# Window attention on one core: three rotating PSUM banks for the transposed scores, one for the small products, and two copies moved to GpSimd

## The chip, the cores and the metric

The kernel runs on one core of a Trainium2 chip. The metric is device time in microseconds of one launch. Names of engines in the profile: PE is TensorE (matmuls; PEld its weight loads), DVE is VectorE, ACT is ScalarE, POOL is GpSimd, SP is SyncE, which issues most DMAs. A q behind an engine's name (SPq, ACTq) is its instruction queue issuing a DMA.

## What is computed

The input x is 16 images of 64 channels and 56 x 56 pixels. A first layer is routed window attention: layer norm over channels, a projection to queries, keys and values, 49 windows of 8 x 8 pixels, for every window the 4 windows with the largest product of window means, then softmax attention of 8 heads over the 256 keys of these windows, plus a 3 x 3 depthwise convolution of the values, an output projection and a residual. A second layer is a spectral filter (FFT convolutions with 16 filters) on the normalised tokens. Cut from the reference:

```python
qkv = xw @ qkv_w + qkv_b
logits = qd * SCALE @ jnp.swapaxes(kd, -1, -2)        # window means
topk_logit, r_idx = jax.lax.top_k(logits, TOPK)
kv_sel = kv_pix[jnp.arange(N)[:, None, None], r_idx]
attn = jnp.einsum('npqhd,npkhd->nphqk', qh * SCALE, kh)
attn = jax.nn.softmax(attn, axis=-1)
out = jnp.einsum('nphqk,npkhd->npqhd', attn, vh).reshape(N, P2, w2, DIM)
out = out + lepe                                       # depthwise 3 x 3 of v
out = out @ wo_w + wo_b
...
x = x + _L0_conv_ref(_ln_c(x), ...)
t = t + _L0_ffn_ref(_ln_t(t), ...)
```

## The kernel before

Two functions make the program: `attention`, which ends near 2,900 us of the span, and `mixer`, the spectral layer, which the change leaves alone.

`attention` works on 8 **pairs** of images (`duos`), the two images of a pair in the two halves of the 128 partitions. A prologue prepares the first pair. Then `body` runs once for each pair d. It has 14 **slots** u: slot u attends for image u // 7 and its window row u % 7. A slot has 7 **steps** w, one for each window. While pair d is attended, the same steps prepare pair d + 1: slots 0 to 7 make its queries, keys and values row by row (`fresh`: slots 0 to 6 start a row; `behind`: slots 1 to 7 finish it), and slots 7 to 13 run its convolution (`conv`). The last pair has nothing to prepare. Every engine has its program written out in this order; it waits on semaphores (`hold`) and never reorders. So each engine's position in the slot and step decides who waits for whom.

One step for the window with number i of a pair, per engine:
- PE: `scores_t` (8 matmuls: keys by queries, the transposed scores, two PSUM banks, L1202), `scores` for the window 11 ahead (`LEAD`) in two halves of two matmuls (L1184), and between the two halves `weighted` for the window before (values by probabilities, L1221). The first halves and second halves lie in PSUM banks 0 and 1.
- DVE: `row_max` for each half of `scores` (L937). The maxima of a slot are split into bf16 terms by POOL (`split_max`), turned by PE (`transpose_max`), copied out by DVE (`copy_max`) at step 4 (`TURN`) and laid by a DMA under the queries of the next slot, so that `scores_t` delivers scores with the maximum taken off.
- ACT: the exponential of the transposed scores (L778, one instruction of 1,024 columns from two banks), and half of the gathers of values (`gather_v`, L701).
- POOL: the gathers of keys for the window two slots ahead (`gather_k`, L539), which may begin when `scores_t` of the step is done, and the other half of the values (L552).

Transposed scores lie in two alternating pairs of banks, 2 and 3, 4 and 5. Bank 6 takes the output of `weighted`. Bank 7 (`misc`) takes six kinds of small products in turn: queries, keys, values, the convolution's projection, and mean and variance of the second layer norm (`mean2`, `variance2`), and at slot 8 the window sums and `logits`. The other small products, `mean` and `variance` of the first layer norm, `values_t` (the values by pixel, in two parts), `project` (the output projection) and the turned maxima, have no bank of their own: each takes bank n % 2 of the scores between two uses, n being the window 11 ahead. The order of the halves makes room for that: the first half of window n uses the bank that the second half of window n - 1 has used.

The three bf16 terms of a query or key row are made in a chain: `first_q` (ACT, from bank 7), `rest_q` (DVE, the remainder in f32), `second_q` (ACT, L663, remainder to bf16), `third_q` (DVE), and the same for keys (L672). SP then stores them with 12 DMAs (`store_q`, `store_k`), and after them, in slot 7, it loads the value rows for the convolution (`load_vh`). `tap` is one of the nine multiply-adds of the convolution on DVE (the first L923, the others L926), placed by the table `TAPS_AT`: two counts for each step, for the place after the first row maximum and after the second. `project_conv` (L1150) and `add_conv` (L932) follow. `normalise` (L954) scales the output of a slot by the sums, `project` (L1157) projects it, `add` (L963) adds it to the residual. A new row of x for `mean` is loaded by SP (`load_x`) into a tile that the convolution uses as well, so the first row of a pair waits for the last `project_conv`.

## Time and profile before

| | us |
|---|---|
| median of 3 runs | 3727.08 |
| lowest and highest | 3723.25, 3728.59 |
| the profiled execution, whole | 3719.64 |
| its span, first to last instruction | 3717.8 |
| attention, first exponential to last | 335.3 to 2897.1 |

The profile is of one execution. A row of the timeline gives the start, the length, the engine, the line, what is written from what, and in brackets the idle time of the engine ahead of it with what ended it. A row of the stretches gives its start and end, its length, the busy time of PE, PEld, DVE, ACT and POOL with their instructions in brackets, the mean granted TensorE clock as a share of 2.4 GHz, the DMA engines' busy share and GB/s. Matmul ends are modelled, so the starts of matmuls are the safer numbers.

### The profile page before, as it was taken

The page shows a single profiled execution, that of the slowest core. Times are in us where ns is not written, and L with a number is a line of the kernel's source. Part 1 is how long each engine was busy: PE and PEld are TensorE (multiplying, and loading weights), DVE is VectorE, ACT ScalarE, POOL GpSimd, SP SyncE. Part 2 cuts the span into 40 slices and gives each one's busy share as a digit, 9 for nine tenths or more (in the row PEclk, how much of TensorE's full clock was granted, in tenths as well). Part 3 has the DMA queues.
Part 4 walks back from the last instruction along what each step waited for, and adds up shares of the span by engine and source line. Part 5 has one row for each costly group of instructions (what it writes and reads, how often), then busy time and mean ns, then how long its engine had stood idle before and what let it go on. Part 6 is the DMA issues. An engine that isn't in the chain of part 4 may idle for free. (4 is left out here: it accounts for less than half of the span.)

```text
span 3717.8 us, 143329 instructions
## 1 busy us (share of the span) xinstructions
PE 2779.8 (75%) x47952; PEld 1800.6 (48%) x47952; DVE 2238.8 (60%) x3629; ACT 1800.6 (48%) x3516; POOL 1539.1 (41%) x5280
## 2 busy tenths in 40 slices
PE   4505877887787788778778877877777367999955
PEld 1202544554454455445445544544445126777745
DVE  3235678667767866876686677668665253344422
ACT  2202755675575567557556755765555222333300
POOL 1012556556655655665565566556654000000000
PEclk9999999998999999999899999999999677899977
DMA  2341554454465446445544644554421586799889
GB/s 73 102 97 47 158 132 107 123 153 113 101 156 132 105 121 157 115 98 153 130 104 115 158 111 109 147 139 103 93 54 37 78 246 151 154 190 182 175 216 289
DMA packets 828723, 485.57 MB, mean 131 GB/s; under 512 B 570951, under 2 KB 807880, under 8 KB 822888
## 3 DMA queue, kind: packets, MB, share of 16 engines
q1 hardware_dynamic: 765392, 410.37, 45.5%
q10 hardware_dynamic: 62720, 67.46, 7.2%
q8 instruction: 335, 5.49, 0.6%
q14 instruction: 276, 2.26, 0.2%
HBM read 264.44 MB, written 209.19 MB: 127 GB/s over the span
## 5 line engine op out<-in xcount | busy, mean ns | idle before, releaser
L937 DVE TENSOR_REDUCE Mx<-ps 128x2 f32<-128x512 f32 x1568 | 1079.2, 689 | 482.0 <-PE ps L1184 461.3
L778 ACT ACTIVATE Pr<-ps 128x1024 f32<-128x1024 f32 x784 | 802.1, 1023 | 876.4 <-PE ps L1202 859.4
L539 POOL COPY Ksel<-Kexp 96x128 int32 x3136 | 897.2, 324 | 595.1 <-PE ps L1202 466.4
L1184 PE MATMUL ps<-Ksel,Qbd 96*128 96x256 bf16 x3136 | 620.4, 281 | 294.5 <-DVE Mx L937 243.1
L1221 PE MATMUL ps<-Pr,Vsel 128*9 128x64 f32 x25088 | 517.2, 223 | 77.3 <-issue 29.6
L1184 PEld LDWEIGHTS ps<-Ksel,Qbd 96*128 96x128 bf16 x3136 | 221.1, 98 | 704.0 <-issue 666.9
L1221 PEld LDWEIGHTS ps<-Pr,Vsel 128*9 128x9 f32 x25088 | 386.5, 92 | 274.9 <-issue 272.3
L1202 PE MATMUL ps<-Qbd,Ksel 99*128 99x128 bf16 x6272 | 494.1, 223 | 5.1 <-DMA Qbd<-MT 3.3
L1202 PEld LDWEIGHTS ps<-Qbd,Ksel 99*128 99x128 bf16 x6272 | 427.9, 99 | 58.1 <-issue 35.7
L552 POOL COPY Vsel<-Vpx 64x72 f32 x1568 | 432.8, 303 | 43.7 <-issue 38.1
L926 DVE SCALAR_TENSOR_TENSOR XT<-VH,taps,XT 128x448 f32<-128x448 f32 x448 | 338.6, 756 | 8.2
L701 ACT ACTIVATE Vsel<-Vpx 64x72 f32 x1568 | 321.8, 251 | 42.1 <-DMA Vpx<-v_dram 21.9
L1157 PE MATMUL ps<-O,woh 128*64 128x448 f32 x448 | 206.5, 586 | 25.0 <-DVE O L954 24.9
L559 POOL CAST Mb<-Mx 128x28 bf16<-128x28 f32 x112 | 28.6, 255 | 458.4 <-DVE Mx L937 458.4
L1150 PE MATMUL ps<-XT,wo 128*128 128x448 f32 x112 | 67.9, 694 | 140.5 <-DVE XT L926 140.3
L1883 PE MATMUL mps<-Vh,Mbd 35*64 35x128 f32 x4096 | 147.1, 302 | 16.3 <-issue 9.2
L709 ACT ACTIVATE O<-ps 128x512 f32<-128x512 f32 x224 | 121.6, 543 | 68.2 <-PE ps L1221 65.3
L963 DVE TENSOR_TENSOR XP<-XP,ps 64x448 f32<-64x448 f32 x112 | 69.3, 619 | 135.1 <-PE ps L1157 115.4
L1883 PEld LDWEIGHTS mps<-Vh,Mbd 35*64 35x64 f32 x4096 | 134.5, 152 | 27.0 <-issue 27.0
L1768 DVE COPY Gs<-mps 128x512 f32<-128x512 f32 x128 | 88.6, 692 | 75.5 <-PE mps L1883 75.5
L2008 PE MATMUL mps<-E,Y 128*128 128x98 f32 x512 | 79.2, 332 | 70.3 <-DMA Y<-y_dram 70.3
L1901 PE MATMUL mps<-Fw,Sin 128*64 128x128 f32 x1024 | 122.8, 284 | 10.4 <-DVE Gs L1768 9.4
(168 smaller groups left out, 3320.8 us busy)
## 6 DMA issues: line engine op xcount, KB each, us to landing
q_dram<-Pq SPq DMA_DIRECT2D x336, 112.0 KB
k_dram<-Pk SPq DMA_DIRECT2D x336, 112.0 KB, 2.2
Kexp<-k_dram ACTq DMA_DIRECT2D x112, 336.0 KB, 4.2
Qbd<-q_dram SPq DMA_DIRECT2D x224, 168.0 KB, 3.6
Vpx<-v_dram ACTq DMA_DIRECT2D x224, 126.0 KB, 3.3
s_dram<-S SPq DMA_DIRECT2D x8, 2048.0 KB, 13.6
Sin<-s_dram SPq DMA_DIRECT2D x64, 256.0 KB
z_dram<-Zs SPq DMA_DIRECT2D x128, 128.0 KB, 2.3
```

Of the source, the lines that this page charges most:

```text
L539: nc.gpsimd.tensor_copy(dst[:, w, :, k, :], src[:, :, bass.ds(win[k] * (PX // 2), PX // 2)])\
L552: nc.gpsimd.tensor_copy(Vsel[par][half, w, k // 2], Vpx[b][half, bass.ds(win[k], 1)])\
L701: nc.scalar.activation(Vsel[par][half, w, k // 2], Vpx[b][half, bass.ds(win[k], 1)], ACT.Copy).then_inc(v_gathered, 1)
L778: nc.scalar.activation(Pr[k][:].rearrange("q c p h x -> q (c p h x)"), ps[:, ST0 + 2 * k:ST0 + 2 * k + 2, :].rearrange("q a b -> q (a b)") ...
L926: nc.vector.scalar_tensor_tensor(out=out, in0=src, scalar=taps[:, k:k + 1], in1=out, op0=ALU.mult, op1=ALU.add).then_inc(tap_done, 1)
L937: nc.vector.tensor_reduce(Mx[u % 2][:, 2 * half:2 * half + 2, w], ps[:, half, :].rearrange("q (p k) -> q p k", p=2), AX.X, ALU.max).then_i ...
L1157: last_mm = mm(side[bank][C * m:C * m + C, :], woh[:, a, :], O[par][:, :, a, :], start=(a == 0), stop=(a == 1))
L1184: last = mm(ps[:, half, (p % 2) * KEYS:(p % 2) * KEYS + KEYS], query(g, w, p, QROWS), Ksel[g % 2][0:QROWS, w, p, :, :].rearrange("r k x -> ...
L1202: last = mm(ps[:, ST0 + 2 * k + c, p * 128:p * 128 + 128], Ksel[u % 2][0:SROWS, w, p, 2 * c:2 * c + 2, :].rearrange("r k x -> r (k x)"), q ...
L1221: last = mm(ps[32 * j:32 * j + HD + 1, OB, col + 64 * a:col + 64 * a + 64], Vsel[u % 2][:, w, c, h, :], Pr[k][:, c, h // 2, h % 2, :], sta ...
L1883: last = mm(ps[C * h:C * h + C, (2 * n + r) % 4, 128 * e:128 * e + 128], Mbd[rows, n, e, :], Vh[rows, :, h, :], start=True, stop=True)
L1901: mm(ps[0:C, bank, col:col + 128], Sin[:, k, b * C:b * C + C], Fw[:, k, 0:2 * NB], start=True, stop=True)
```

## The change

1. **Three rotating banks.** The transposed scores of a step are two half steps of 512 columns. Half step number s uses bank 2 + s % 3. Semaphores count half steps: PE waits for each, ACT takes the exponential of each by itself.
2. **A bank for the small products.** Bank 5 (`side`) takes `mean`, `variance`, both `values_t` and `project`, each after the one before it has been read (`empty2`). They move to other places in the step. Only the turned maxima still use a score bank, bank 0.
3. **The halves of `scores` come in one order**, first 0, then 1 (`halves`), but for the step in which the maxima are turned, where 1 comes first.
4. **`second_q` and `second_k` of the main loop go from ACT to POOL**, at the start of steps 2 and 5.
5. On DVE, `centre`, `add`, `normalise`, `rest_q`, `rest_k`, `invert` change places around the row maxima, and the first tap goes from step 0 to step 1. On ACT, `keep_vt` and `keep_v` come ahead of the exponential, and `log_var` goes from step 3 to step 4.

```diff
-TAPS_AT = [(0, 1), (0, 1), (0, 1), (1, 1), (0, 1), (1, 1), (1, 0)]
+TURNED = (TURN + LEAD) % NWIN
+TAPS_AT = [(0, 0), (1, 1), (0, 1), (1, 1), (0, 1), (1, 1), (1, 0)]
...
-        ST0, OB, MISC = 2, 6, 7
+        ST0, ST_BANKS, SIDE_BANK, OB, MISC = 2, 3, 5, 6, 7
-        side = [ps[:, b, 0:ROW] for b in range(2)]
+        side = ps[:, SIDE_BANK, 0:ROW]
...
         def place(n, half):
-            return n * 2 + (half == n % 2) + 1
+            return n * 2 + (half ^ (n % NWIN == TURNED)) + 1
+        def halves(aw):
+            return (1, 0) if aw == TURNED else (0, 1)
...
+            def second_q(t):
+                hold(pool, "pool", q_res, t + 1)
+                nc.gpsimd.tensor_copy(Pq[t % NWIN % 2][:, 1, :], Rq[:, :]).then_inc(q_part1, 1)
...
+                    if w == 2 and 1 <= u <= NWIN and not last:
+                        second_q(e * NWIN + u - 1)
+                    if w == 5 and 1 <= u <= NWIN and not last:
+                        second_k(e, u - 1)
...
+                    if w == 3 and behind:
+                        keep_vt(lag, 0, SIDE_BANK)
+                    if w == 4 and behind:
+                        keep_v(lag)
+                    if w == 5 and behind:
+                        keep_vt(lag, 1, SIDE_BANK)
...
-                    nc.scalar.activation(Pr[k][:].rearrange("q c p h x -> q (c p h x)"),
-                                         ps[:, ST0 + 2 * k:ST0 + 2 * k + 2, :].rearrange("q a b -> q (a b)"),
-                                         ACT.Exp, scale=SCALE).then_inc(exp_done, 1)
+                    for c in range(2):
+                        step = (g * NWIN + w) * 2 + c
+                        hold(act, "act", st_ready, step + 1)
+                        nc.scalar.activation(Pr[k][:, c].rearrange("q p h x -> q (p h x)"),
+                                             ps[:, ST0 + step % ST_BANKS, :],
+                                             ACT.Exp, scale=SCALE).then_inc(exp_done, 1)
...
-                hold(pe, "pe", exp_done, g * NWIN + w - 1)
                 for c in range(2):
+                    step = (g * NWIN + w) * 2 + c
+                    hold(pe, "pe", exp_done, step - ST_BANKS + 1)
...
+                    if w == 2 and g >= 2:
+                        project(g - 2, (u - 2) % UNITS, *empty2)
+                        empty2 = (proj_added, g - 1)
                     if more:
-                        scores(n, 1 - bank)
+                        scores(n, halves(aw)[0])
...
+                    if w == 0 and fresh:
+                        mean(t, side, *empty2)
...
                     if more:
-                        if turned is not None:
-                            hold(pe, "pe", *turned)
-                        scores(n, bank)
+                        if w == TURN:
+                            hold(pe, "pe", mt_copied, g + 2)
+                        scores(n, halves(aw)[1])
+                    if w == 2 and behind:
+                        values_t(lag, 0, SIDE_BANK, *empty2)
+                    if w == 3 and fresh:
+                        variance(t, side, *empty2)
+                    if w == 4 and behind:
+                        values_t(lag, 1, SIDE_BANK, *empty2)
```

**PE around step 2 of a slot that makes queries and keys.** The rows run from the end of step 1 (keys) into step 3; `O,woh` is `project`, `wv,Xn` is `values_t`, `Sq,ones` is `variance`, `9x64 x16` is `weighted`, `128x128 x8` is `scores_t`, `128x256 x2` is half of `scores`. Before:

```order
L1118 MATMUL ps<-Xn,wk 128x448
L1184 MATMUL ps<-Ksel,Qbd 128x256 x2
L1202 MATMUL ps<-Qbd,Ksel 128x128 x8
L1157 MATMUL ps<-O,woh 64x448 x2
L1184 MATMUL ps<-Ksel,Qbd 128x256 x2
L1221 MATMUL ps<-Pr,Vsel 9x64 x16
L1184 MATMUL ps<-Ksel,Qbd 128x256 x2
L1202 MATMUL ps<-Qbd,Ksel 128x128 x8
L1109 MATMUL ps<-Sq,ones 128x448
```

And the same place after the change:

```order
L1135 MATMUL ps<-Xn,wk 128x448
L1201 MATMUL ps<-Ksel,Qbd 128x256 x2
L1219 MATMUL ps<-Qbd,Ksel 128x128 x8
L1174 MATMUL ps<-O,woh 64x448 x2
L1201 MATMUL ps<-Ksel,Qbd 128x256 x2
L1238 MATMUL ps<-Pr,Vsel 9x64 x16
L1201 MATMUL ps<-Ksel,Qbd 128x256 x2
L1146 MATMUL ps<-wv,Xn 64x2x64 x4
L1219 MATMUL ps<-Qbd,Ksel 128x128 x8
```

The first part of `values_t` has come from step 1 to the end of step 2, behind the second half of the scores, and `variance` has left the start of step 3.

**DVE at the start of slot 8.** `XC<-ps,wob,XC` is `add_conv`, `Mx<-ps` a row maximum, `XT<-VH,taps` the first tap, `qw` and `kw` the window means that PE's `logits` wait for, `O<-O,Rb` is `normalise`. Before:

```order
L932 SCALAR_TENSOR_TENSOR XC<-ps,wob,XC 128x448
L937 TENSOR_REDUCE Mx<-ps 128x2 x2
L923 TENSOR_SCALAR XT<-VH,taps 128x448
L897 TENSOR_SCALAR qw<-ps,bq 128x49
L898 TENSOR_SCALAR kw<-ps,bk 128x49
L937 TENSOR_REDUCE Mx<-ps 128x2
L954 TENSOR_TENSOR O<-O,Rb 128x896
```

And after the change:

```order
L949 SCALAR_TENSOR_TENSOR XC<-ps,wob,XC 128x448
L954 TENSOR_REDUCE Mx<-ps 128x2 x2
L971 TENSOR_TENSOR O<-O,Rb 128x896
L914 TENSOR_SCALAR qw<-ps,bq 128x49
L915 TENSOR_SCALAR kw<-ps,bk 128x49
L954 TENSOR_REDUCE Mx<-ps 128x2
L940 TENSOR_SCALAR XT<-VH,taps 128x448
```

The first tap, which needs the value rows from memory, now stands behind `normalise`, the window means and one row maximum more.

## Rows read from the trace of the kernel before

**Rows 1.** The page's first line.

```profile
span 3717.8 us, 143329 instructions
```

**Rows 2.** Stretches: slots 0, 1, 2-6, 7, 8, 9-13 of pair 4; 2-7 of the last.

```profile
1311.50:1337.40 25.90, 20.02 (x325) 12.05 (x325) 13.93 (x23) 14.09 (x29) 12.93 (x48) 0.93 0.43 105
1337.40:1363.30 25.90, 22.32 (x345) 13.43 (x343) 17.48 (x29) 17.45 (x34) 14.16 (x51) 1.00 0.46 111
1363.30:1475.10 111.80, 98.95 (x1683) 61.99 (x1681) 76.18 (x127) 81.16 (x162) 62.61 (x235) 1.00 0.60 153
1475.10:1498.10 23.00, 19.00 (x340) 12.13 (x344) 19.74 (x34) 14.44 (x29) 13.74 (x46) 1.00 0.64 178
1498.10:1526.60 28.50, 18.54 (x332) 11.33 (x335) 18.12 (x38) 11.06 (x24) 13.27 (x46) 0.88 0.42 103
1526.60:1637.10 110.50, 84.50 (x1593) 51.68 (x1586) 96.30 (x150) 61.03 (x126) 75.47 (x235) 0.98 0.44 105
2668.70:2781.90 113.20, 85.59 (x1878) 56.16 (x1878) 69.66 (x109) 66.71 (x139) 63.34 (x276) 1.00 0.29 60
```

**Rows 3.** Who waited for whom: total us, times, longest us.

```profile
PE ps L1184 <- DVE Mx L937: 243.1, 439, 1.5
```

**Rows 4.** Timeline of PE, one ordinary step in the last pair.

```profile
2743.11 0.39 PE L1184 MATMUL ps<-Ksel,Qbd 96*128 96x256 bf16 x2
2743.34 0.61 PE L1202 MATMUL ps<-Qbd,Ksel 99*128 99x128 bf16 x8
2744.49 0.38 PE L1184 MATMUL ps<-Ksel,Qbd 96*128 96x256 bf16 x2 [0.54 <-DVE Mx L937]
2744.94 0.64 PE L1221 MATMUL ps<-Pr,Vsel 128*9 128x64 f32 x32
2745.51 0.39 PE L1184 MATMUL ps<-Ksel,Qbd 96*128 96x256 bf16 x2
```

**Rows 5.** Timeline of DVE, the row maximum inside that step.

```profile
2743.65 0.69 DVE L937 TENSOR_REDUCE Mx<-ps 128x2 f32<-128x512 f32 x1 [0.34 <-PE ps L1184]
```

**Rows 6.** Timeline of ACT, the exponential of that step.

```profile
2744.17 1.02 ACT L778 ACTIVATE Pr<-ps 128x1024 f32<-128x1024 f32 x1 [0.94 <-PE ps L1202]
```

**Rows 7.** Timeline of PE, fourth pair, slot 4: `values_t`; scores behind `project`.

```profile
1409.79 1.09 PE L1129 MATMUL ps<-wv,Xn 128*64 128x128 f32 x8
...
1416.26 0.38 PE L1184 MATMUL ps<-Ksel,Qbd 96*128 96x256 bf16 x2 [0.29 <-DVE XP L963]
```

**Rows 8.** Timeline of DVE, slot 11's end: `add_conv` behind the last row maximum.

```profile
1591.18 0.68 DVE L932 SCALAR_TENSOR_TENSOR XC<-ps,wob,XC 128x448 f32<-128x448 f32 x1 [0.80 <-PE ps L1150]
```

**Rows 9.** Timeline of DVE in slot 8.

```profile
1505.69 0.45 DVE L923 TENSOR_SCALAR XT<-VH,taps 128x448 f32<-128x448 f32 x1 [5.33 <-DMA VH<-vimg_dram]
```

**Rows 10.** Timeline of PE in slot 8.

```profile
1506.65 0.37 PE L1144 MATMUL ps<-kw,qw 64*49 64x49 f32 x2 [4.90 <-DVE kw L898]
```

**Rows 11.** Timeline of PE in slot 0.

```profile
1313.98 1.67 PE L1104 MATMUL ps<-XT,ones 128*128 128x448 f32 x2 [2.67 <-DMA XT<-in_x]
```

**Rows 12.** Groups by line and shape: count, busy us, mean ns, idle before.

```profile
L709 ACT ACTIVATE O<-ps 128x512 f32<-128x512 f32 x112 | 66.9, 597 | 16.2 <-PE ps L1221 14.0 <-issue 0.6
L663 ACT ACTIVATE Pq<-Rq 128x448 bf16<-128x448 f32 x56 | 32.3, 577 | 7.8 <-DVE Rq L875 6.7
L539 POOL COPY Ksel<-Kexp 96x128 int32 x3136 | 897.2, 324 | 595.1 <-PE ps L1202 466.4 <-issue 83.1 <-DMA Kexp<-k_dram 38.5
L523 POOL TENSOR_TENSOR Sq<-Cen 128x448 f32<-128x448 f32 x56 | 52.2, 932 | 179.5 <-DVE Cen L857 179.5
L954 DVE TENSOR_TENSOR O<-O,Rb 128x896 f32<-128x896 f32 x112 | 122.0, 1089 | 3.7 <-DMA Rb<-rsums_dram 3.7
L963 DVE TENSOR_TENSOR XP<-XP,ps 64x448 f32<-64x448 f32 x112 | 69.3, 619 | 135.1 <-PE ps L1157 115.4 <-DMA XP<-xp_dram 18.5 <-issue 0.9
```

**Rows 13.** One line's instructions: count, shortest, median and longest ns.

```profile
L926 DVE SCALAR_TENSOR_TENSOR XT<-VH,taps,XT x448: 576/678/1850, 214.6 to 2625.1; 128x448 f32<-128x448 f32 x150
```

More of the change, by code:

```diff
@@ L764, in slot @@
                         inv_std2(load[0] * NWIN + load[1])
-                    if w == 2 and behind:
-                        first_k(e, u - 1)
                     if not (last and u == UNITS - 1):
@@ L939, in row_max, with copy_max @@
                                         AX.X, ALU.max).then_inc(max_done, 1)
-            def copy_max(g, bank):
+            def copy_max(g):
                 hold(dve, "dve", mt_ready, g + 1)
@@ L954, in normalise, with add @@
                 nc.vector.tensor_tensor(flat, flat, Rb[:, :], ALU.mult).then_inc(on_ready, 1)
-            def add(d, u, g, bank):
+            def add(d, u, g):
                 m, i = u // NWIN, u % NWIN
@@ L1000, in _ @@
             for n in range(LEAD):
-                for half in (1 - n % 2, n % 2):
+                for half in halves(n % NWIN):
                     row_max(n, n // NWIN, n % NWIN, half)
-            copy_max(0, LEAD % 2)
+            copy_max(0)
             def slot(d, u, first, last):
@@ L1023, in slot @@
                         add_conv(ct - 1)
-                    if w == 0 and fresh:
-                        centre(t, side[n % 2])
-                    if w == 2 and g >= 2:
-                        add(d if u > 1 else d - 1, (u - 2) % UNITS, g - 2, n % 2)
+                    if w == 0 and behind:
+                        rest_q(lag)
+                    if w == 3 and behind:
+                        rest_k(e, u - 1)
                     if w == TURN and not (last and u == UNITS - 1):
-                        copy_max(g + 1, n % 2)
+                        copy_max(g + 1)
                     if w == 6 and fresh:
@@ L1036, in slot @@
                     if more:
[L1037 to L1041 removed]
+                        row_max(n, au, aw, halves(aw)[0])
+                    if w == 0 and fresh:
+                        centre(t, side)
                     if w == 1 and before is not None:
                         scale2(before[0] * NWIN + before[1])
[L1044 to L1045 removed]
+                    if w == 2 and g >= 2:
+                        add(d if u > 1 else d - 1, (u - 2) % UNITS, g - 2)
                     if w == 6 and behind:
@@ L1053, in slot @@
                     if more:
-                        row_max(n, au, aw, n % 2)
+                        row_max(n, au, aw, halves(aw)[1])
+                    if w == 0 and g >= 2:
+                        normalise(g - 2, u % 2)
+                    if w == 2 and prev:
+                        invert(g - 1)
                     if w == 3 and behind:
                         third_q(lag)
-                    if w == 2 and prev:
-                        invert(g - 1)
                     if conv and TAPS_AT[w][1]:
@@ L1150, in project_conv, with project @@
                 mm(misc, wo[:, :], Lp[:, :], start=True, stop=True).then_inc(conv_ready, 1)
-            def project(g, u, bank, s, value):
+            def project(g, u, s, value):
                 m, par = u // NWIN, u % 2
@@ L1176, in scores @@
                 g, w = n // NWIN, n % NWIN
-                if half != n % 2:
+                if half == halves(w)[0]:
                     hold(pe, "pe", k_gathered, n * TOPK + TOPK)
@@ L1247, in _ @@
             for n in range(LEAD):
-                for half in (1 - n % 2, n % 2):
+                for half in halves(n % NWIN):
                     scores(n, half)
-            transpose_max(0, LEAD - 1, LEAD % 2)
+            transpose_max(0, LEAD - 1)
             def slot(d, u, first, last):
@@ L1317, in slot @@
                         empty = (vs_ready, lag + 1)
-                    if w == (4 if behind else 3) and load is not None:
-                        late_t = load[0] * NWIN + load[1]
-                        mean2(late_t, load[1], load[0] * UNITS + NWIN + load[1], *empty)
-                        empty = (cen2_ready, late_t + 1)
                     if w == 5 and load is not None and not behind:
```

99 lines of the change are left out of this document (43 added, 56 removed).

## The prediction

> **What bounds the kernel now.** I read the stretches first, then the waits, then the timeline of one slot of each kind. The profiled execution took 3719.6 us, its span 3717.8 [rows 1]; the median of the runs is 7.4 above the execution, so I sum against 3719.6 and add 7.4 at the end.
>
> The stretches [rows 2] show three regimes, and none is saturated. In slots 2 to 6 PE is busy 98.95 of 111.8 us, so 19.8 of 22.4 a slot, and DVE 15.2. In slots 9 to 13 DVE is busy 96.3 of 110.5, so 19.3 of 22.1, and PE 16.9. In the last pair, which prepares nothing, a slot takes 113.2 / 6 = 18.9 with PE at 14.3 and no engine above that: here a loop sets the pace. Slots 0, 1 and 8 are longer than their neighbours, 25.9, 25.9 and 28.5.
>
> The loop is seen in one ordinary step of the last pair [rows 4, 5]. The second half of the scores starts at 2743.11, its row maximum at 2743.65 (0.54 later), takes 0.69, and 0.15 after its end, at 2744.49, PE starts the next window's first half, which uses the same bank; PE had waited 0.54. Then `weighted` starts after 0.45 and the second half after another 0.57: 1.38 + 1.02 = 2.40 us a step, 1.86 without the wait. Over the program PE waits 243.1 us in 439 places for row maxima [rows 3].
>
> **Part 1: the halves in one order.** A half's bank is now asked for a whole step after its row maximum was asked for, so the wait of 0.54 has some 1.86 us of other work over it. Only the step in which the maxima are turned, and the one behind it, keep the short distance: at step 4 half 1 comes first right after the half 1 of step 3, at step 5 half 0 right after the half 0 of step 4. So 5 of 7 steps lose the wait.
> In the last pair a slot loses 5 x 0.54 = 2.7 and the wait behind `project`, which no longer stands between two uses of a score bank (0.29 in the like place of another slot [rows 7]) and finds `normalise` done earlier, for which I add 0.2: 3.2 us in all. The first two slots and the end have other work, so I count 12 of 14: **38 us**.
>
> **Part 2: the slots bound by PE (2 to 6, 35 of them).** PE idles 2.57 a slot. With a wait goes a drain too: two matmuls count 0.38 as busy where the next one waits, but the next one starts 0.23 after them where nothing waits [rows 4], so some 5 waits give back 0.75 more. Against this, bank 5 makes new waits, since each product there waits until the one before it is read:
> - `project`, then `add`, then `values_t` at the end of step 2. DVE takes the row maximum ahead of `add`: 0.54 + 0.69 + 0.62 [rows 12] + 0.15, less about 0.1 by which DVE's instructions overlap, is 1.9 after the scores start; PE arrives there after 0.45 + 0.57 + 0.23 [rows 4] = 1.25. Wait 0.65 (was 0.29).
> - `log_var`, now behind the exponentials of step 4, then the second `values_t`. An exponential starts 0.83 after `scores_t` starts [rows 4, 6], so a half about 0.6 after; two halves and `log_var` of about 0.6 each ([rows 12], 512 columns from PSUM in 0.597) and 0.15 make 2.55; PE arrives after 0.61 + 0.38 + 0.57 + 0.23 [rows 4], 1.8, and the small turn. Wait 0.65.
> - `scale` stands behind the second row maximum of step 5 and ahead of `queries`: 0.54 + 0.69 + about 0.6 (half the columns of `normalise`'s 1.089 [rows 12]) + 0.15 against 0.23 + 0.61 + 0.38 + 0.57. Wait 0.2 to 0.4, I take 0.3.
> - the two short distances of part 1, one of them behind other products: 0.4.
>
> Gain 2.57 + 0.75 - 2.0 = 1.3 a slot, **46 us**. Slot 1 is the same with the second layer norm in it, and its POOL square stays on the path: 1.3 x 7 = **9**.
>
> **Part 3: the slots bound by DVE (9 to 13, 35 of them).** DVE does the same work, and idles 2.84. `add_conv` still waits 0.80 for the last tap's projection [rows 8]; with the turn and a place at the slot's start I leave 1.65. Gain 1.2 a slot, **42 us**. Slot 7 idles 3.26 on DVE and has the two POOL copies beside its taps: I leave 2.0, gain 1.3 x 7 = **9**.
>
> **Part 4: slot 8.** DVE waits 5.33 at the first tap for the value rows [rows 9], and PE waits 4.90 at `logits` [rows 10] because the window means stand behind that tap. The load is issued by SP behind twelve stores, which do not move against `copy_max`. The tap moves behind `normalise` (1.09), the window means (about 0.4) and one row maximum (0.69): 2.2 later; but DVE gets there about 1.0 sooner by the waits that it loses, so I leave a wait of 4.1. The means come ahead of the tap, so `logits` no longer waits. DVE's work is 18.1 [rows 2]; 18.1 + 4.1 + 1.7 for what part 3 leaves = 23.9 against 28.5: 4.6 x 7 = **32 us**.
>
> **Part 5: slot 0.** PE waits 2.67 at `mean` for a row of x [rows 11]. Now half of the scores and `weighted` stand ahead, 0.38 + 0.57, so 1.7 are left. Five waits for row maxima go, 2.7; I take off 0.4 for new ones: 3.2 x 7 = **22 us**. The granted clock is 0.93 here and 0.88 in slot 8 [rows 2]; I count nothing for it.
>
> **Edits that I cost at nothing.** Two exponentials of 512 columns take 2 x 0.597 where one took 1.02: 0.17 x 784 = 133 us of ACT work more, less 98 copies of 0.577 [rows 12] that leave it, 57. ACT is busy 81.2 of 111.8 at its fullest [rows 2], which hides it; uncovered it would cost 76. The copies on POOL: the trace has none of this shape. 128 columns take 0.324, 448 columns from two inputs 0.932 [rows 12]; I take 0.6, a little nearer to the first, which also reads one input. `third_q` and `third_k` come more than a step later, and POOL is busy 62.6 of 111.8, so 98 x 0.6 = 59 us are hidden, unless they stretch DVE (below). Three banks in place of four: PE now needs the first exponential of the step before, in place of the last of two steps before. It starts about 0.6 after `scores_t` and ends by 1.2, and a step has at least 1.86. Nothing. SP's queue keeps its order.
>
> Sum: 38 + 46 + 9 + 42 + 9 + 32 + 22 = 198. 3719.6 - 198 + 7.4 = **3529**, rounded to 3530.
>
> **The rivals.**
> *The waits on bank 5 are hidden* because DVE and ACT run ahead. For it: DVE is busy 15.2 of 22.4 there. Then the 2.0 a slot of part 2 come back in 42 slots, 84 us: 3446.
> *The waits only change their name.* In slots 1 to 7 bank 5 makes products wait in one row, which may cost PE what the row maxima did: parts 2 and slot 7 give nothing (64 less), and DVE in slots 9 to 13 keeps half its gain (21 less): 3615. For it: PE's waits there were already spread over several engines' evictions.
> *POOL's copies stretch DVE.* The taps take 576 ns at best, 678 in the median and up to 1850 [rows 13]; something holds them up, and POOL's copies run all the time beside them. If each of the 98 copies held DVE up by its whole 0.6 on the path, 59 us come back: 3589. Against it: DVE is the bound in slot 7 alone of the seven, which gives 8. The Trainium skill says in "SBUF — State Buffer", Who interferes with whom, that a VectorE instruction with two SBUF inputs contends with a GpSimd instruction that reads SBUF, the loser blocked for the whole instruction; the spread of the taps agrees (1850 against 576 ns), and by the rule `third_q`, `third_k` and the taps are those that can be hit.
> *The exponentials queue behind evictions, and the kernel is slower.* At steps 3, 4 and 5 of slots 1 to 7 ACT now takes `keep_vt` or `keep_v` before the exponential, and both wait for a product on PE that itself waits. If each such head costs the slot its whole wait of 0.65 and a `values_t` of 1.09 [rows 7], 1.74, then 3 x 49 x 1.74 = 256 go against the 198: 3785. It decides from 198 / 147 = 1.35 us for each head. Against it: PE needs these exponentials a step later, at `weighted`.
>
> **How the numbers follow.** Forecast 0.45, hidden waits 0.16, renamed waits 0.20, stretched DVE 0.08, slower 0.08, nothing that shows 0.03. About 0.2% is what a measurement of this kernel can tell from no change. Faster 0.89, same 0.03, slower 0.08. The range 3430 to 3640 takes in the first four cases with the bounds above; outside are the slower case, no change, and the edges of the second and third.
>
> **What the profile after would show.** Right: PE's waits for row maxima fall from 243 to under 90, a step in the last pair near 1.9, its slots near 15.7, slots 2 to 6 near 21.1 with waits of PE for `add` and `log_var` about 0.6 each, slots 9 to 13 near 20.9 with DVE over 90% busy, slot 8 near 24 with the wait for the value rows still about 4 and none at `logits`. Wrong: waits of PE for exponentials, of DVE for POOL's copies, or taps that grow.

## The result and the profile after

The changed kernel takes 3572.49 us in the median of 4 runs (3561.54 to 3586.22), the kernel before, run beside it, 3725.16 (3721.75 to 3728.59). The ratio is 0.9592, 95% interval 0.9557 to 0.9627: 153 us faster. The forecast was 3530, a gain of 198, with a range of 3430 to 3640: the time is in the range, and a quarter of the gain did not come. The profiled execution is the longest of the four, 3586.22 us, 133 less than the one profiled before.

The stretches of the new kernel, which answer to [rows 2]: slots 0, 1, 2 to 6, 7, 8 and 9 to 13 of the fourth pair, then slots 2 to 7 of the last.

```profile
1263.40:1291.10 27.70, 21.72 (x327) 13.59 (x324) 14.53 (x23) 14.39 (x36) 13.50 (x48) 0.82 0.43 104
1291.10:1316.30 25.20, 21.92 (x375) 13.74 (x375) 19.01 (x30) 16.53 (x41) 15.71 (x53) 1.00 0.49 115
1316.30:1425.50 109.20, 95.93 (x1653) 60.60 (x1651) 77.85 (x125) 76.19 (x185) 69.89 (x243) 1.00 0.61 155
1425.50:1449.10 23.60, 19.11 (x332) 12.16 (x332) 19.84 (x35) 13.70 (x36) 16.03 (x48) 0.95 0.68 185
1449.10:1475.60 26.50, 21.42 (x326) 13.72 (x324) 18.08 (x38) 11.51 (x30) 14.70 (x46) 0.69 0.43 108
1475.60:1579.30 103.70, 82.77 (x1599) 51.59 (x1598) 92.16 (x150) 63.38 (x160) 74.58 (x235) 0.99 0.47 110
2558.50:2656.60 98.10, 84.06 (x1845) 56.72 (x1843) 66.64 (x108) 68.79 (x181) 65.57 (x267) 0.97 0.34 69
```

Slots 2 to 7 of the last pair went from 113.2 to 98.1 and slots 9 to 13 from 110.5 to 103.7. Slots 2 to 6, the longest term of the forecast, gave only 111.8 to 109.2. Slot 0 is longer in this pair than before, 27.7 against 25.9, at a granted clock of 0.82, and slot 8 stands at 0.69.

One pair is not enough for slots that vary by 2 us, so the lengths below are averages over the second to seventh pair, each from the first exponential of a slot to that of the next:

| slots | before | after | forecast, all pairs | came, all pairs |
|---|---|---|---|---|
| last pair, whole | 269.6 | 240.2 | 38 | 29 |
| 2 to 6, together | 112.06 | 109.33 | 46 | 19 |
| 1 | 25.91 | 24.88 | 9 | 7 |
| 9 to 13, together | 110.73 | 106.18 | 42 | 32 |
| 7 | 23.94 | 22.81 | 9 | 8 |
| 8 | 29.71 | 26.58 | 32 | 22 |
| 0 | 26.08 | 25.19 | 22 | 12 |

The last column is the difference times 7, but for the last pair, which comes once, and for slot 0, where the first pair alone went from 23.9 to 17.3 and the six others give 0.89 each. Its sum is 129 of the 133 us between the two executions. So the parts fall short by 69 us in these two executions, where the medians fall short by 45; to which slots the other 24 belong is not shown by one profile, but for slots 9 to 13 (below).

The waits of PE after (total us, times, longest us), the first of them to be set beside [rows 3]:

```profile
PE ps L1201 <- DVE Mx L954: 69.7, 135, 1.4
PE ps L1209 <- POOL Mb L578: 39.6, 47, 3.2
PE ps L1146 <- DVE XP L980: 31.8, 48, 0.9
PE ps L1139 <- DVE Rk L901: 25.2, 22, 2.1
PE ps L1238 <- ACT O L726: 22.0, 36, 0.8
PE ps L1146 <- ACT Rs L657: 17.7, 41, 0.4
```

The wait for row maxima fell from 243.1 to 69.7 us (the forecast said under 90). The third row is `values_t` behind `add`, and the last `values_t` behind `log_var`: both were forecast, with 0.65 each. The second, fourth and fifth were not forecast. They are seen in one slot of the fourth pair, slot 3, in PE's timeline:

```profile
1345.68 1.06 PE L1146 MATMUL ps<-wv,Xn 128*64 128x128 f32 x8 [0.62 <-DVE XP L980]
...
1349.07 0.99 PE L1139 MATMUL ps<-Xn,wv 128*128 128x448 f32 x2 [0.99 <-DVE Rk L901]
...
1353.14 0.84 PE L1146 MATMUL ps<-wv,Xn 128*64 128x128 f32 x6 [0.44 <-ACT Rs L657]
...
1355.35 0.63 PE L1238 MATMUL ps<-Pr,Vsel 128*9 128x64 f32 x32 [0.60 <-ACT O L726]
...
1357.83 0.99 PE L1131 MATMUL ps<-Xn,wq 128*128 128x448 f32 x2 [0.28 <-DVE Xn L880]
```

`values` (L1139) waits 0.99 for `rest_k`, and `weighted` of step 4 waits 0.60 for the copy of the output, `copy_o`. DVE's timeline says why the first is late:

```profile
1348.09 0.33 DVE L966 RECIPROCAL rsums<-sums 128x28 f32<-128x28 f32 x1 [1.95 <-DMA sums<-O]
1348.34 0.58 DVE L901 SCALAR_TENSOR_TENSOR Rk<-ps,bk,Pk 128x448 f32<-128x448 f32 x1
```

`rest_k` now stands behind `invert` (the reciprocal), and that waits 1.95 us for a DMA that has nothing to do with keys. And ACT's, of the second:

```profile
1352.36 0.64 ACT L657 ACTIVATE Rs<-ps,eps 128x448 f32<-128x448 f32 x1
1353.12 0.58 ACT L661 ACTIVATE Rs<-Rs 128x448 f32<-128x448 f32 x1
1353.72 0.41 ACT L718 ACTIVATE Vsel<-Vpx 64x72 f32 x2
1354.16 0.60 ACT L726 ACTIVATE O<-ps 128x512 f32<-128x512 f32 x1
```

With `log_var` and `inv_std` moved to step 4, `copy_o` comes 1.2 us later in a step in which PE needs the bank that it clears.

The ordinary step of the last pair, to be set beside [rows 4]:

```profile
2607.35 0.63 PE L1238 MATMUL ps<-Pr,Vsel 128*9 128x64 f32 x32
2607.92 0.39 PE L1201 MATMUL ps<-Ksel,Qbd 96*128 96x256 bf16 x2
2608.22 0.61 PE L1219 MATMUL ps<-Qbd,Ksel 99*128 99x128 bf16 x8
2608.76 0.38 PE L1201 MATMUL ps<-Ksel,Qbd 96*128 96x256 bf16 x2
2609.22 0.63 PE L1238 MATMUL ps<-Pr,Vsel 128*9 128x64 f32 x32
```

From one `weighted` to the next it is 1.87 us, where it was 2.40, and no wait is left in it.

### The profile page after: what moved, and what is told of

Same layout as the page of the kernel before. It is cut to its first block and busy times, and to the rows that moved or that the text cites. A ratio compares the mean times of both kernels' runs of the same rounds, so it can differ in the third digit from the quotient of the medians.

```text
span 3584.4 us, 145374 instructions
## 1 busy us (share of the span) xinstructions
PE 2746.3 (77%) x47952; PEld 1799.2 (50%) x47952; DVE 2243.0 (63%) x3629; ACT 1778.7 (50%) x4202; POOL 1616.6 (45%) x5378
## 5 line engine op out<-in xcount | busy, mean ns | idle before, releaser
L544 POOL COPY Ksel<-Kexp 96x128 int32 x3136 | 925.4, 333 | 464.4 <-PE ps L1219 340.3
L803 ACT ACTIVATE Pr<-ps 128x512 f32<-128x512 f32 x1568 | 850.4, 594 | 537.5 <-PE ps L1219 514.2
L1201 PE MATMUL ps<-Ksel,Qbd 96*128 96x256 bf16 x3136 | 633.7, 285 | 80.8 <-DVE Mx L954 69.7
L1238 PE MATMUL ps<-Pr,Vsel 128*9 128x64 f32 x25088 | 524.6, 226 | 84.8 <-ACT Pr L803 22.1
L1219 PE MATMUL ps<-Qbd,Ksel 99*128 99x128 bf16 x6272 | 505.3, 225 | 6.0 <-DMA Qbd<-MT 3.3
L1201 PEld LDWEIGHTS ps<-Ksel,Qbd 96*128 96x128 bf16 x3136 | 231.6, 100 | 378.3 <-issue 329.8
L1146 PE MATMUL ps<-wv,Xn 128*64 128x128 f32 x784 | 117.4, 295 | 63.0 <-DVE XP L980 31.8
L704 ACT ACTIVATE Vt<-ps 64x512 f32<-64x512 f32 x112 | 59.7, 533 | 204.7 <-PE ps L1146 204.7
L528 POOL TENSOR_TENSOR Sq<-Cen 128x448 f32<-128x448 f32 x56 | 52.2, 932 | 230.1 <-DVE Cen L874 230.1
L971 DVE TENSOR_TENSOR O<-O,Rb 128x896 f32<-128x896 f32 x112 | 147.9, 1320 | 4.4 <-DMA Rb<-rsums_dram 4.4
```

Of the source, the lines that this page charges most:

```text
L544: nc.gpsimd.tensor_copy(dst[:, w, :, k, :], src[:, :, bass.ds(win[k] * (PX // 2), PX // 2)])\
L803: nc.scalar.activation(Pr[k][:, c].rearrange("q p h x -> q (p h x)"), ps[:, ST0 + step % ST_BANKS, :], ACT.Exp, scale=SCALE).then_inc(exp_ ...
L971: nc.vector.tensor_tensor(flat, flat, Rb[:, :], ALU.mult).then_inc(on_ready, 1)
L1201: last = mm(ps[:, half, (p % 2) * KEYS:(p % 2) * KEYS + KEYS], query(g, w, p, QROWS), Ksel[g % 2][0:QROWS, w, p, :, :].rearrange("r k x -> ...
L1219: last = mm(ps[:, ST0 + step % ST_BANKS, p * 128:p * 128 + 128], Ksel[u % 2][0:SROWS, w, p, 2 * c:2 * c + 2, :].rearrange("r k x -> r (k x)"),
L1238: last = mm(ps[32 * j:32 * j + HD + 1, OB, col + 64 * a:col + 64 * a + 64], Vsel[u % 2][:, w, c, h, :], Pr[k][:, c, h // 2, h % 2, :], sta ...
```

## The experiments

All edits are to the changed kernel, whose ratio is 0.9592 (0.9557 to 0.9627).

**Which part carries the gain: the order of the halves undone.**

```diff
-            return n * 2 + (half ^ (n % NWIN == TURNED)) + 1
+            return n * 2 + (half == n % 2) + 1
...
-            return (1, 0) if aw == TURNED else (0, 1)
+            return (1 - n % 2, n % 2)
...
-                        transpose_max(g + 1, held)
+                        transpose_max(g + 1, held, n % 2)
```

> The changed kernel with the halves of the scores again in alternating order (the half that came second comes first in the next step), and the turned maxima in the bank of that step; three score banks, side bank, copies on POOL stay. Part 1 of the prediction: each step of the last pair has its wait of 0.54 for the row maximum again, 5 steps a slot, so slots of 16.3 become about 18.7, and PE's waits for row maxima rise from 70 to over 200 us. Theory 1 (the order carries the gain in all slots): nearly all of the 153 comes back, about 3700. Theory 2 (outside the last pair the side bank carries it, since the products no longer stand between two uses of a score bank, and PE or DVE hide the short waits): only the last pair's 29 and as much again in the other slots come back, about 3625.

3725.06 us, ratio 1.0029 (1.0002 to 1.0056): the whole gain is gone, and theory 1 holds beyond its own number. PE's waits, and a step in the last pair:

```profile
PE ps L1201 <- DVE Mx L954: 274.2, 402, 2.9
```

```profile
2680.95 0.38 PE L1201 MATMUL ps<-Ksel,Qbd 96*128 96x256 bf16 x2 [0.54 <-DVE Mx L954]
...
2683.35 0.38 PE L1201 MATMUL ps<-Ksel,Qbd 96*128 96x256 bf16 x2 [0.54 <-DVE Mx L954]
```

The step is 2.40 us again, to the hundredth what it was in the kernel before, and the wait 0.54. Slots 2 to 6 are 23.9 each: 2.0 above the changed kernel, and 1.5 above the kernel before. So in these slots the order is worth about 2.0, and the rest of the change, under the old order, costs up to 1.5; this profile is of the longest of ten executions, 26 us above their median. In it the rest gains about 50 us in slots 8 and 9 to 13 (25.1, and 21.7 each) and loses about 85 in slots 0 to 6; by the medians the two nearly cancel. So the rest of the change, the side bank and the three banks in it, wins nothing as a whole under the old order. What the two do, by the code, is to let the halves keep one order, since no product has to stand between two uses of a score bank. That is argued: no run had the one order without the side bank.

**The two queues that were not foreseen.** First each alone, then both.

```diff
-                    if w == 3 and behind:
-                        rest_k(e, u - 1)
...
+                    if w == 2 and behind:
+                        rest_k(e, u - 1)
                     if w == 2 and prev:
                         invert(g - 1)
```

> The changed kernel with one move on DVE: rest_k stands at the end of step 2 ahead of invert, in place of at the start of step 3 behind it. Theory 1 (part 2 of the sum came out 27 us short because bank 7's products wait behind invert, which waits for the sums DMA): the 25.2 us that PE waits at `values` for rest_k in 22 places go, slots 2 to 6 fall from 21.9 to about 21.4, the time from 3572 to about 3548. Theory 2 (the slot is held by another chain and the wait only moves to the next product): PE's wait at `values` goes, but those of values_t or `weighted` grow by as much, slots 2 to 6 stay at 21.9, 3572 within 6.

3556.96 us, ratio 0.9557 (0.9504 to 0.9610). The waits of `values` in the main loop are gone; 12.5 of the 25.2 us had been in the prologue, so the expectation was twice too large. Slots 2 to 6 fall from 21.9 to 21.6.

```diff
                         log_var(t, side)
+                    if w == 4:
+                        copy_o(g, u % 2, 0)
+                    if w == 4 and fresh:
                         inv_std(t)
```

> The changed kernel with one move on ACT: at step 4 copy_o stands right behind log_var, ahead of inv_std and of the gathers of values. Theory 1 (the second unforeseen wait): `weighted` of step 4 no longer waits 0.6 us for copy_o (22.0 us in 36 places), slots 0 and 2 to 6 fall by about 0.4 each, the time to about 3553. Theory 2: the wait goes over to another product or to `queries` by way of a later inv_std, 3572 within 6.

3554.98 us, ratio 0.9552 (0.9513 to 0.9590). No wait for `copy_o` is left; slots 2 to 6 fall to 21.45 and slot 0 to 24.1, but PE's wait for `rest_k` grows from 25.2 to 36.9 us. Neither run alone is clear of the changed kernel by its interval.

> Both single moves together: rest_k ahead of invert on DVE (alone: 13 us under the changed kernel by the ratios) and copy_o right behind log_var on ACT (alone: 15 under it, while PE's wait for rest_k grew from 25 to 37 us). Theory 1 (two queues held the same slots in turn, so the moves together give more than their sum): PE's waits for rest_k and for copy_o are both near 0, slots 2 to 6 fall from 21.9 to about 20.7 and slot 0 to about 24.2, ratio to the kernel before near 0.948. Theory 2 (the sum and no more): slots 2 to 6 near 21.1, ratio 0.9517. Theory 3 (a third wait takes over): ratio 0.955, like each alone.

3533.73 us, ratio 0.9510 (0.9469 to 0.9550), now clear of it: 0.0082, or 30 us. That is theory 2, the sum of the two. Slots 2 to 6 stand at 21.08 in the mean; in the fourth pair (the stretch is to be set beside the third one above, and beside [rows 2]):

```profile
1287.19:1391.77 104.58, 96.47 (x1690) 61.36 (x1687) 78.35 (x127) 75.92 (x185) 70.16 (x244) 1.00 0.63 160
```

PE is busy 96.5 of 104.6 us. Part 2 of the forecast had 1.3 a slot, from 22.4 to 21.1; without the two queues, which it left out, that is what comes. Slot 7 did not share in it: it is 24.5 in the mean, where the changed kernel has 22.8.

**The copies on POOL.** `second_q` and `second_k` back on ACT, behind the exponentials of steps 1 and 5.

```diff
+                    if w == 1 and behind:
+                        second_q(lag)
+                    if w == 5 and behind:
+                        second_k(e, u - 1)
```

> The changed kernel with second_q and second_k on ACT again, behind the exponentials of steps 1 and 5, and gone from POOL. Theory 1 (the copies' place is worth little: ACT has 33 of 109 us free in slots 2 to 6): 3572 within 10. Theory 2 (they stand on ACT ahead of what PE waits for): 0.58 a copy comes back, up to 57 us, 3629. Theory 3 (POOL's copies hold up DVE's two-input instructions): faster, the taps fall from 741 ns in the mean by some 10 or more in slots 7, and slots 1 to 7 by up to 1.1 each, 3520.

3579.60 us, ratio 0.9632 (0.9598 to 0.9667). The interval overlaps that of the changed kernel, so theory 1 stands: by the ratios their place is worth 15 us, which is not told apart from nothing. The taps have the same median, 677 ns, in both kernels, but they are no test of theory 3: they stand in slots 7 to 13, the copies in slots 1 to 7, and 2 of 448 taps ran beside a copy. `scale2` (the scaling of the second layer norm, `U<-Cen,Rs`, two inputs in SBUF) did meet it. Its shortest, median and longest in ns, with the copies on POOL, and then on ACT:

```profile
L991 DVE TENSOR_TENSOR U<-Cen,Rs x56: 607/615/1711, 551.6 to 2787.4; 128x448 f32<-128x448 f32 x56
```

```profile
L983 DVE TENSOR_TENSOR U<-Cen,Rs x56: 608/616/939, 553.5 to 2784.5; 128x448 f32<-128x448 f32 x56
```

With the copies on POOL it took 1.68 to 1.71 us in 12 places, all beside a copy, in slots 1 and 2. One of them is in the fourth pair of the changed kernel; DVE's timeline, then POOL's:

```profile
1318.61 1.64 DVE L971 TENSOR_TENSOR O<-O,Rb 128x896 f32<-128x896 f32 x1
...
1320.77 1.68 DVE L991 TENSOR_TENSOR U<-Cen,Rs 128x448 f32<-128x448 f32 x1
```

```profile
1318.37 0.93 POOL L528 TENSOR_TENSOR Sq<-Cen 128x448 f32<-128x448 f32 x1 [1.73 <-DVE Cen L874]
...
1321.42 0.55 POOL L562 CAST Pq<-Rq 128x448 bf16<-128x448 f32 x1
```

So the copies do stretch DVE work, by about 1 us in these 12 places. What theory 3 said of the time does not come: without the copies slots 1 and 2 are 24.3 and 20.9 in place of 24.9 and 21.1, some 5 us in all, and the kernel as a whole is not faster. The upper row is another stretch that the change made: `normalise`, moved to the end of step 0, now runs beside POOL's square of the layer norm and took 1.54 to 1.64 us there in 47 places; in the kernel before its mean was 1.09 and its longest 1.23. That is some 25 us more of DVE work, in slots 0 to 6. Whether any of it is on the path no run shows.

**Slot 8: the taps, the wait for the value rows, the clock.** First the old table.

```diff
-TAPS_AT = [(0, 0), (1, 1), (0, 1), (1, 1), (0, 1), (1, 1), (1, 0)]
+TAPS_AT = [(0, 1), (0, 1), (0, 1), (1, 1), (0, 1), (1, 1), (1, 0)]
```

> The changed kernel with the old places of the nine taps (first tap at step 0, one at step 1). Theory 1 (part 4 of the prediction, 4.6 a slot of which 3.1 came): the wait for the value rows is again above 5 us and PE waits at `logits` for the window means behind it, slot 8 grows from 26.6 to about 29, and the rest stays: 17 us, ratio 0.964. Theory 2 (slot 8 is longer because its clock falls to half, whatever makes PE idle): slot 8 within 1 us of 26.6 at a granted clock of about 0.7, ratio 0.959.

3596.37 us, ratio 0.9665 (0.9636 to 0.9694), 27 us more; slot 8 is 30.1, as long as before the change, and PE waits 3.1 to 6.8 at `logits` again. Theory 1 holds, though DVE's wait for the value rows came to 2.5 to 5.2 where above 5 was expected, and the tap's move is the whole of part 4. Then the taps of slot 8 begun later still:

```diff
+TAPS_8 = [(0, 0), (0, 0), (1, 1), (1, 1), (1, 1), (1, 1), (1, 0)]
...
+                taps_at = TAPS_8 if u == NWIN + 1 else TAPS_AT
```

> The changed kernel with the taps of slot 8 alone begun two steps in (none at steps 0 and 1, two each at steps 2 to 5, one at step 6). Theory 1 (DVE's wait for the value rows makes PE idle, the clock falls to half for some 15 us, and this is what slot 8 costs above its neighbours): the wait goes, the clock stays above 0.9, and slot 8 falls from 26.6 to about 22, where the sixth pair of the run with alternating halves stood at a clock of 0.98; 7 x 4.5 = 31 us, ratio 0.951. Theory 2 (the wait goes, the clock falls all the same): about 25, 11 us, ratio 0.956. Theory 3 (two taps a step hold the row maxima, nothing is won): 26.6.

3566.28 us, ratio 0.9597 (0.9560 to 0.9634): nothing. DVE's wait for the value rows is gone from slot 8, which falls from 26.6 to 25.6 in the mean. Its stretch in the second, third and fifth pair:

```profile
813.67:840.18 26.51, 21.40 (x325) 13.38 (x323) 18.34 (x38) 11.47 (x31) 15.12 (x46) 0.72 0.47 123
1128.16:1151.14 22.98, 18.60 (x325) 11.83 (x323) 18.29 (x38) 11.49 (x31) 13.76 (x46) 0.82 0.57 143
...
1752.97:1780.32 27.35, 22.96 (x327) 14.61 (x326) 18.25 (x38) 11.56 (x31) 14.69 (x46) 0.68 0.42 102
```

At a clock of 0.82 it is 23, at 0.68 to 0.72 it is 26.5 to 27.4. But PE stands still for hardly less time than before, 4.3 us in this slot against 4.6 in the changed kernel; the turned maxima alone wait up to 3.2 us for POOL's split, as there. The next run tried to hold the clock up and to leave every wait.

```diff
+            def fill(count):
+                for _ in range(count):
+                    mm(ps[0:HD + 1, OB, 384:448], identb[:, 0:HD + 1], identb[:, 0:PX], start=True, stop=True)
...
+                        fill(12)
                         logits(e)
+                        fill(6)
```

> The changed kernel with small extra matmuls (64 columns into a part of the output bank that is overwritten later) where PE stands still around slot 8: 16 ahead of project_conv in slot 7, 12 ahead of `logits`, 6 ahead of the second half of step 1, 10 in step 2, 20 ahead of the turned maxima. No engine is made to do its work sooner. Theory 1 (slot 8 is long because PE's granted clock falls to half after these idle stretches): the clock in slot 8 rises from 0.70 to above 0.9 and the slot falls from 26.6 to about 23, ratio near 0.9525. Theory 2 (the waits themselves are the length, the clock only goes with them): clock up, slot 8 within 1 us of 26.6, ratio 0.959. Theory 3 (the matmuls stand on the path): slot 8 longer by the 2 to 4 us that they take.

3573.63 us, ratio 0.9593 (0.9561 to 0.9624), the changed kernel's own. The clock rose only part of the way, to 0.73 to 0.87 from 0.63 to 0.78, and slot 8 stayed at 26.6. Two of its seven stretches:

```profile
813.60:839.87 26.27, 20.12 (x374) 13.48 (x372) 17.97 (x38) 11.48 (x30) 14.80 (x46) 0.87 0.44 113
...
1435.20:1463.02 27.82, 22.82 (x373) 15.13 (x371) 18.32 (x38) 11.52 (x31) 14.74 (x46) 0.73 0.45 118
```

So a clock that is higher by a tenth, 0.80 in the mean against 0.70, did not shorten the slot while the waits stayed (PE stands still 4.7 us in it); the extra matmuls take time on PE too, so this is not a clean test. Theory 1 fell in both runs, but neither took PE's waits away and neither brought the clock above 0.9. How much of slot 8 each takes stays open.

**Slot 0: `mean` and `centre` a step later in this slot.**

```diff
-                    if w == 0 and fresh:
+                    if w == (0 if u else 1) and fresh:
                         mean(t, side, *empty2)
```

> The changed kernel with `mean` and centre of slot 0 one step later, as in no other slot. Theory 1 (part 5 came out 16 us short because PE waits up to 3.5 us for the row of x, whose load starts behind the last projection of the slot before, and the clock falls behind that wait): the wait is below 1 us, the clock of slot 0 rises from 0.81 to 0.93 to nearly 1, slot 0 falls from 25.2 to about 22.5, ratio near 0.954. Theory 2 (the chain from the load by centre, square and variance sets the slot, wherever `mean` stands): variance or `queries` waits in its place, slot 0 stays within 1 us of 25.2, ratio 0.959.

3567.58 us, ratio 0.9563 (0.9528 to 0.9598), by itself not clear of the changed kernel. Slot 0 falls from 25.2 to 23.6, and PE's waits for the row of x from 14.3 us in 6 places to 4.5 in 4: the direction is theory 1's, about half of its size. In the three pairs where the wait is below 0.3 the slot takes 22.3 to 22.4, as theory 1 had it; in the two where it is still 1.7 and 2.0 it takes 25.2 and 26.6. (The text above counts 16 us missing from part 5, by the six later pairs alone; with the first pair it is 10.) With the two other moves:

> rest_k ahead of invert, copy_o behind log_var, and `mean` of slot 0 a step later, all three. If slot 0's wait was on the path beside the two queues: 0.951 less 0.004 to 0.005, ratio near 0.946, slots 2 to 6 near 21.1, slot 0 near 22. If not: 0.951 again.

3531.87 us, ratio 0.9469 (0.9437 to 0.9502). Slot 0 is 21.7, slots 2 to 6 are 21.05 each. This version beats the kernel before and the changed one, by intervals that do not meet: 198 us under the kernel before by the ratio, 195 by the medians. Its interval overlaps that of the two moves alone, so slot 0's share in it is told by the slot, 21.7 against 23.9, and not by the time. That this is the forecast's gain is in part chance: the last pair gives 25 of 38, slot 7 gives 3 of 9 and slot 8 gives 16 of 32, while slot 0 gives 30 where 22 were forecast.

**The turned maxima.** In the last pair too PE waits for them, as in its slot 5; PE's timeline first, then POOL's:

```profile
2618.84 0.22 PE L1209 MATMUL ps<-identb,Mb 128*84 128x128 bf16 x1 [0.91 <-POOL Mb L578]
```

```profile
2617.12 0.20 POOL L572 CAST Mb<-Mx 128x28 bf16<-128x28 f32 x1 [2.06 <-DVE Mx L954]
...
2618.30 0.24 POOL L578 TENSOR_TENSOR Mb<-Mr,Mb 128x28 bf16<-128x28 f32 x1 [0.18 <-POOL Mb L576]
```

POOL waits for the last row maximum of the slot, and its four small operations, each behind the one before, take 1.4 us. Two runs tried to give them time. Half a step first:

```diff
+                        scores(n, halves(aw)[0])
+                    if w == TURN and not (last and u == UNITS - 1):
+                        transpose_max(g + 1, held)
```

> The changed kernel with the turned maxima one half of scores later: on PE transpose_max stands behind the first half of step 4's scores, on DVE copy_max behind the first row maximum. Theory 1 (PE stands still for POOL's split of the maxima, 39.6 us in 47 places, because the last row maximum of step 3 is the second half's): this wait falls by the 0.4 to 0.6 that a half takes, the last pair's slots from 16.3 to about 15.8, in all 20 to 25 us, ratio 0.953. Theory 2 (the second half of step 4 waits for copy_max in its place): ratio 0.959.

3584.72 us, ratio 0.9638 (0.9605 to 0.9671): no gain. PE's wait for POOL fell to 3.6 us, but 33.1 us of wait for `copy_max` came, and the wait for row maxima rose from 69.7 to 104.0. That is theory 2. Then a whole step, on top of the three moves:

```diff
-TURN = 4
+TURN = 5
...
-                    if w == TURN - 1 and not (last and u == UNITS - 1):
+                    if w == TURN - 2 and not (last and u == UNITS - 1):
```

> The three moves of the run before, and the maxima turned at step 5 in place of 4 (on PE and DVE; POOL's split stays at step 3, so it has a step more). Theory 1 (part 1 missed the chain last row maximum of a slot, POOL's four operations of 1.4 us, transpose_max: PE waits 0.9 us for it in an ordinary slot of the last pair and up to 3.2 in slot 8): PE's wait for POOL's split, 39.4 us in 48 places, falls below 10, the last pair's slots fall from 16.3 to about 15.6, slot 8 by 1 to 2, and the ratio from 0.947 to about 0.939. Theory 2 (the maxima then come too late for the next slot's first transposed scores): the same time waits at step 0 for the DMA that lays them, ratio 0.947 or above.

3637.99 us, ratio 0.9767 (0.9741 to 0.9793): slower by 0.030 than with the three moves alone, by intervals that do not meet. The stretches of slots 6 and 7 of the last pair, and of slots 9 to 13 of the first and fifth pair:

```profile
2677.56:2692.67 15.11, 13.46 (x316) 9.20 (x314) 11.05 (x19) 11.51 (x30) 11.43 (x46) 1.00 0.23 46
2692.67:2707.89 15.22, 13.60 (x316) 9.25 (x314) 11.05 (x19) 11.56 (x31) 11.16 (x46) 1.00 0.21 38
```

```profile
526.00:639.21 113.21, 95.52 (x1598) 57.66 (x1597) 92.70 (x150) 63.65 (x160) 74.88 (x235) 0.86 0.43 101
...
1809.64:1929.50 119.86, 103.18 (x1598) 61.67 (x1597) 94.04 (x150) 63.66 (x160) 74.41 (x235) 0.78 0.40 96
```

Where nothing is prepared theory 1 is right: no wait of the turned maxima for POOL is left, and at full clock slots 2, 3, 6 and 7 take 15.1 to 15.5, where the changed kernel's best is 15.6. But slots 9 to 13 grew from 20.9 to 22.9 each, and slots 2 to 6 from 21.05 to 21.9. Step 5 of slots 9 to 13 has two taps on DVE, and now the short distance between two row maxima lies in it as well; PE's wait for row maxima is 137.4 us, where it was 72.2 with the three moves, and the clock over these slots is 0.78 to 0.92, where it was 0.95 to 0.99. Neither theory had this; that the taps are the cause was not tried by moving them.

## Why the prediction was right and where it missed

**What bounds the kernel, and part 1's mechanism: right.** The loop through the one bank set the pace; a step went from 2.40 to 1.87 (forecast 1.86), and the order undone brought back every microsecond. **Part 1's size** was 38 and 29 came. The step that failed is "so I count 12 of 14": slots 2 to 8 of the last pair gave 2.7 each (18.5 to 20.3 before, 15.6 to 17.5 after), the other seven, with layer norms in them, 1.5. The forecast slot of 15.7 was met in two of the seven, at full clock; slots 2, 7 and 8 took 16.0 to 16.3 at full clock too. Here are slots 3, 5 and 6 of the last pair.

```profile
2574.78:2592.31 17.53, 15.20 (x289) 10.22 (x280) 10.64 (x18) 11.41 (x31) 11.75 (x49) 0.84 0.38 84
...
2609.47:2625.02 15.55, 13.13 (x308) 8.96 (x297) 10.55 (x18) 11.41 (x30) 10.29 (x43) 1.00 0.31 62
2625.02:2640.58 15.56, 13.49 (x316) 9.23 (x314) 11.21 (x19) 11.50 (x30) 11.28 (x47) 1.00 0.20 37
```

**Part 2: the wrong term, 27 us.** The forecast listed the waits on bank 5, and these came as listed: 0.62 for `add` and 0.44 for `log_var` where 0.65 each stood, 0.28 for `scale` where 0.3 stood. What failed is the list: it followed the side bank alone, and not the two queues in which a moved instruction changed its neighbours, `rest_k` behind `invert` and `copy_o` behind `inv_std`. The two moves gave 30 us, and slots 2 to 6 then stand at the 21.1 that was forecast. The 0.4 for the two short distances did not come: PE's wait for row maxima is 0.1 in slot 2 and nothing in slots 3 to 6. The notes on edits "costed at nothing" should have held these two moves.

**Part 3: right in kind, 32 for 42.** DVE idles 2.3 us a slot in slots 9 to 13 of the fourth pair (92.2 busy of 103.7, so 89%, where over 90% was forecast), and 1.65 was left. Much of the shortfall is this one execution's: in the four runs whose edits leave these slots alone (`rest_k` moved, late taps in slot 8, extra matmuls, `mean` of slot 0) they take 20.96 to 21.06 each, against 21.23 in the changed kernel's profile and the 20.9 that was forecast. That is some 7 of the 10 us.

**Part 4: 22 for 32.** The move of the tap does the work, as the old table shows: 3.5 a slot. DVE's wait for the value rows, forecast as 4.1, came to 1.8 to 4.0. The steps that failed are two terms that were not in the sum: `logits` still waits 0.8 to 1.1 in six of the seven pairs, where no wait was forecast, and the turned maxima wait 1.8 to 3.2 for POOL or for the row maximum ahead of it, where they had waited 0.7. The sum also counted nothing for the clock, which fell in slot 8 from 0.78 to 0.70 in the mean of seven pairs; what that cost stays open.

**Part 5: 12 for 22.** The step is "1.7 are left": PE waits 3.48 for the row of x in the fourth pair, and 1.53 in the fifth.

```profile
1267.76 0.99 PE L1121 MATMUL ps<-XT,ones 128*128 128x448 f32 x2 [3.48 <-DMA XT<-in_x]
```

```profile
1581.71 0.99 PE L1121 MATMUL ps<-XT,ones 128*128 128x448 f32 x2 [1.53 <-DMA XT<-in_x]
```

In all these waits are 14.3 us in 6 places, in the kernel before as in the changed one. The load is issued 0.1 us behind the last projection of the slot before, in both kernels. From its issue to the start of `mean` 2.6 to 3.0 us passed in the kernel before, and 2.7 to 4.6 in the changed one: 4.59 in the fourth pair, 2.67 in the fifth. Where it is 2.7, in the third and fifth pairs, the wait is 1.6 and 1.5, so what stands ahead of `mean` shortened it as forecast; in the other four pairs the transfer took longer, which the forecast, with one price for it, did not allow for. Why it took longer stays open. `mean` a step later gave back 1.6 a slot.

**Edits costed at nothing.** The halved exponentials take 594 ns in the mean, as reckoned; PE's waits for exponentials rose from 14.7 to 22.1 us in all, which was not in the sum. A copy on POOL has a median of 552 ns, where 600 was taken; that the copies cost time is not shown. `normalise` in its new place was costed at nothing without a look at POOL, and took half a microsecond more in 47 places.

**The rivals.** "Waits on bank 5 are hidden" is out: they are there. "The waits only change their name" came true for 27 of the 46 us of part 2, by two waits that it did not name. "Stretched DVE" had the mechanism and not the price: 12 `scale2` were stretched by about 1 us each, 2 of 448 taps met a copy, and the 59 us did not come. Of the instructions that can be hit it named `third_q`, `third_k` and the taps; `scale2` and `normalise`, which were hit, it did not name. What holds up the long taps is another instruction on POOL: the 35 that ran beside its squares have a median of 1158 ns, the others 676. The Trainium skill says in "SBUF — State Buffer", Who interferes with whom, that a VectorE instruction with two SBUF inputs contends with a GpSimd instruction that reads SBUF. The trace agrees for the copies and the squares (1.68 against at most 0.94 us for `scale2`, 1.63 against 1.09 for `normalise`); beside POOL's gathers alone, which read SBUF too, `normalise` took 1.08 to 1.20. "Exponentials behind evictions" did not come, beyond these 7 us.

## What to carry to other kernels

When a short wait sits in every step, look at how far apart two uses of one buffer are in the program, before looking for more buffers: here the alternating order, put back alone, took the whole gain with it, and the new bank, by the code, is what made the one order possible. When instructions are moved, go through each queue row by row and ask what now stands directly ahead of whom; one reciprocal with a DMA behind it, ahead of an eviction, cost as much as a forecast wait. A wait for a transfer needs a range for the transfer's own time: here the load of one row took 2.6 to 3.0 us before the change and 2.7 to 4.6 after it. And a move of work on VectorE should be checked against what GpSimd runs at that time.

## What the runs showed of the hardware that was not expected

The granted clock moved with the waits. In the last pair of the kernel before it was 1.00 in slots 2 to 7; in the faster kernel slot 3 stood at 0.84 and took 17.5 us where slots 2, 5 and 6, at full clock, took 16.3, 15.6 and 15.6. Over the whole program it went from 0.935 to 0.924 in the two profiled executions, while the kernel became faster. Ahead of the fall in slot 8 of the fourth pair PE had stood still for 1.11, 0.50 and 0.98 us; extra matmuls in those places raised the clock only in part.

Of POOL's bf16 copies of 128 x 448, the shortest took 550 ns, the median 552 and one 1473. That one ran beside a `normalise` of 1.51 us that had begun 0.46 us ahead of it, and it ended 0.42 behind that one's end. A row maximum, whose one input lies in PSUM, took 0.69 us beside a copy (88 places) as elsewhere.
